# Feature vectors stored once, samples innermost, in a recommendation tower

## The diff under test

`fixed_t`, the two buffers `feats` and VectorE's copies between them go. One array `feats` holds all vectors as [128 partitions, 27 slots, 512 samples]. The dense vectors are loaded into it, ScalarE's copies of table products and of transposed groups write it with neighbouring samples side by side, and a pair product reads its sample's 27 values, as weights and as moving operand, with a step of 512 words. The waits that guarded the buffers go too, and `y_row` stands in a part of `distance`.

```diff
--- before.py
+++ after.py
@@ -137,8 +137,7 @@
         ids_bc = sb("ids_bc", [CHUNK_ROWS, BUFFERS, BATCH], I32)
         distance = sb("distance", [CHUNK_ROWS, ACT_CHUNKS, BATCH])
         onehot = sb("onehot", [CHUNK_ROWS, BUFFERS, CHUNKS, BATCH], F32R)
-        fixed_t = sb("fixed_t", [P, FIXED, BATCH])
-        feats = [sb(f"feats_{b}", [P, P * SLOTS]) for b in "ab"]
+        feats = sb("feats", [P, SLOTS, BATCH])
         z = sb("z", [P, TILES, KTILES, P])
         w1 = sb("w1", [P, KTILES, NEURONS_1])
         w2_sb = sb("w2_sb", [P, NT_1, NEURONS_2])
@@ -147,9 +146,9 @@
         mask_sb = sb("mask_sb", [P, KTILES], I32)
         h1 = sb("h1", [P, NT_1, P])
         h2 = sb("h2", [P, NT_2, P])
-        y_row = sb("y_row", [1, BATCH])
         warm_up = sb("warm_up", [1, 2])
 
+        y_row = distance[0:1, 0, :]
         identity = const_sb[:, 0:P]
         row_id = const_sb[0:CHUNK_ROWS, P:P + CHUNKS]
         minus_row_id = const_sb[0:CHUNK_ROWS, P + CHUNKS:P + 2 * CHUNKS]
@@ -188,7 +187,6 @@
         rows_landed = [[sem(f"rows_{t}_{g}") for g in range(len(GROUPS))] for t in range(TILES)]
         turned_full = sem("turned_full")
         turned_read = sem("turned_read")
-        feats_fixed = sem("feats_fixed")
         gram_unit = sem("gram_unit")
         z_copied = sem("z_copied")
         z_merged = sem("z_merged")
@@ -207,7 +205,7 @@
 
         def slots(t, first, count):
 
-            return feats[t % 2][:, :].rearrange("p (s f) -> p f s", f=SLOTS)[:, first:first + count, :]
+            return feats[:, first:first + count, t * P:(t + 1) * P]
 
         def column_view(t, q, j, first_col):
 
@@ -255,7 +253,7 @@
             sp.wait_ge(w1_more_cleared, 1)
             for strip, kts in DENSE_STRIPS:
                 sp.dma_start(w1_more[strip, kts, :], w1_second[strip, kts, :]).then_inc(w1_loaded, 16)
-            sp.dma_start(fixed_t[:, 0, :], dense_t).then_inc(dense_loaded, 16)
+            sp.dma_start(feats[:, 0, :], dense_t).then_inc(dense_loaded, 16)
             sp.dma_start(mask_sb[:, :], pair_mask).then_inc(mask_loaded, 16)
             for strip, kts in DENSE_STRIPS:
                 sp.dma_start(z[strip, :, kts, :], dense_rows[strip, :, kts, :]).then_inc(z_dense, 16)
@@ -317,7 +315,7 @@
                     last.then_inc(turned_full, 1)
 
             def pairs(t, units=range(UNITS), interleaved=False):
-                pe.wait_ge(feats_fixed, (4 if t < 2 else t + 3))
+                pe.wait_ge(dense_loaded, 16)
                 pe.wait_ge(turned_read, (t + 1) * len(GROUPS))
                 if t < 2:
                     for b in range(BUFFERS):
@@ -331,7 +329,7 @@
                         k, column = divmod(i, PER_BANK)
                         for j in group:
                             sample = UNIT_SAMPLES * j + i
-                            vectors = feats[t % 2][:, sample * SLOTS:(sample + 1) * SLOTS]
+                            vectors = feats[:, :, t * P + sample]
                             last = pe.matmul(
                                 gram[STRIP * j:STRIP * j + SLOTS, 2 * (t % 2) + k,
                                      column * SLOTS:(column + 1) * SLOTS],
@@ -441,14 +439,12 @@
 
             def copy_product(v, b):
                 act.wait_ge(product_done[b], v + 2)
-                act.activation(fixed_t[:, bass.ds(BUFFERS * v + b + 1, 1), :], gram[:, b, :].unsqueeze(1), ACT.Copy
+                act.activation(feats[:, bass.ds(BUFFERS * v + b + 1, 1), :], gram[:, b, :].unsqueeze(1), ACT.Copy
                                ).then_inc(product_copied[b], 1)
 
             def copy_turned(t, groups):
                 for g in groups:
                     n = t * len(GROUPS) + g
-                    if t >= 2:
-                        act.wait_ge(gram_unit, (t - 1) * UNITS)
                     act.wait_ge(turned_full, n + 1)
                     first = FIXED + GATHERED.index(GROUPS[g][0])
                     act.activation(slots(t, first, len(GROUPS[g])), turned[n % 2][:, 0:len(GROUPS[g]), :], ACT.Copy
@@ -540,12 +536,6 @@
                 dve.tensor_tensor(table_lo[:, b], table_raw[:, b], table_hi[:, b].bitcast(F32), ALU.subtract
                                   ).then_inc(lo_done[b], 1)
 
-            def fixed_slots(t, first, count):
-                if t >= 2:
-                    dve.wait_ge(gram_unit, (t - 1) * UNITS)
-                dve.tensor_copy(slots(t, first, count), fixed_t[:, first:first + count, t * P:(t + 1) * P]
-                                ).then_inc(feats_fixed, 1)
-
             def merge_columns(t):
                 for j in range(UNITS):
                     dve.wait_ge(z_copied, t * UNITS + j + 1)
@@ -573,20 +563,10 @@
 
             dve.wait_ge(w1_loaded, 16 * (1 + len(DENSE_STRIPS)))
             dve.tensor_tensor(w1[:, :, :], w1[:, :, :], w1_more, ALU.add).then_inc(w1_summed, 1)
-            dve.wait_ge(dense_loaded, 16)
-            for b in range(BUFFERS):
-                dve.wait_ge(product_copied[b], ROUNDS + (b < BUFFERS - 1))
-            fixed_slots(0, 0, FIXED - 1)
-            fixed_slots(1, 0, FIXED - 1)
-            dve.wait_ge(product_copied[BUFFERS - 1], ROUNDS + 1)
-            fixed_slots(0, FIXED - 1, 1)
-            fixed_slots(1, FIXED - 1, 1)
             dve.wait_ge(mask_loaded, 16)
             dve.wait_ge(params_loaded, 16)
             merge_columns(0)
-            fixed_slots(2, 0, FIXED)
             merge_columns(1)
-            fixed_slots(3, 0, FIXED)
             relu_1(0)
             relu_2(0)
             relu_1(1)
```

## The program it belongs to

```python
e = jnp.stack([tbl_0[ids[:, 0]], ..., tbl_25[ids[:, 25]]], axis=1)      # 512 x 26 x 128
combined = jnp.concatenate([dense[:, None, :], e], axis=1)              # 512 x 27 x 128
interactions = jnp.einsum('bfd,bgd->bfg', combined, combined)
iu, ju = jnp.triu_indices(27, k=1)
z = jnp.concatenate([dense, interactions[:, iu, ju]], axis=1)
h = jnp.concatenate([z, dense], axis=1)
h = jnp.maximum(h @ W_top1 + b_top1, 0.0)                               # 607 -> 512
h = jnp.maximum(h @ W_top2 + b_top2, 0.0)                               # 512 -> 256
y = h @ W_top3                                                          # 256 -> 1
```

## The kernel as it stood

| what | before |
|---|---|
| time, median of 3 runs | 130.72 us (129.93 to 130.92) |
| the profiled execution, first to last instruction (span) | 127.1 us |
| TensorE matmul busy | 104.5 us, 82% of the span |
| GpSimd busy | 79.8 us, 63% |
| ScalarE busy | 75.5 us, 59% |
| VectorE busy | 65.1 us, 51% |
| mean granted TensorE clock | 0.960 |
| the pair products' share of the chain that ended last | 23% of the span |

### One profiled run, no edit

The page is one execution under the profiler, slowest core; times in us unless marked ns, Lnnn a source line. Parts: engine busy times, 40 slices in busy tenths (PEclk is TensorE's granted clock), DMA queues, the critical chain, the costliest instruction groups (busy, mean ns, idle before and its releaser), DMA issues.

```text
span 127.1 us, 3559 instructions
## 1 busy us (share of the span) xinstructions
PE 104.5 (82%) x1444; PEld 86.7 (68%) x1444; DVE 65.1 (51%) x148; ACT 75.5 (59%) x156; POOL 79.8 (63%) x72
## 2 busy tenths in 40 slices
PE   0004999999999998992599999998999894999992
PEld 0003776646556885471589999997999773998890
DVE  4106797596698592929403698920246320066211
ACT  4036697596698999929046666287167736355111
POOL 1878888888888888888777887878787720000000
PEclk9999999999999999999559999999999999599999
DMA  2996478576486999742121202112121210000000
GB/s 54 244 237 180 150 218 234 156 209 231 136 231 206 260 246 229 249 133 92 41 67 44 67 26 67 41 41 67 41 67 46 62 41 0 5 5 5 0 0 1
DMA packets 6218, 14.08 MB, mean 111 GB/s; under 512 B 1963, under 2 KB 2387, under 8 KB 6056
## 3 DMA queue, kind: packets, MB, share of 16 engines
q1 hardware_dynamic: 4028, 9.41, 26.5%
q0 software_dynamic: 2176, 4.46, 12.7%
HBM read 13.87 MB, written 0.00 MB: 109 GB/s over the span
## 4 chain that ended last, share of the span: by engine, by line
PE 43%; DMA 31%; DVE 10%; SPq 6%; issue 5%; ACT 4%; DVEq 0%; ACTq 0%
PE gram L335 23%; DMA ids_bc<-ids_onehot_dram 19%; PE gram L348 12%; DMA rows<-w_second_dram 11%; PE layer L361 4%; DVE onehot L537 3%; PE turned L316 3%; DVE z L555 2%; DVE table_lo L540 2%; ACT z L461 2%; SPq L239 2%; SPq L240 2%; PE layer L370 1%; ACT feats_b L454 1%; DVE feats_a L546 1%
## 5 line engine op out<-in xcount | busy, mean ns | idle before, releaser
L278 POOL DMA_INDIRECT rows<-tbl_dram,ids_sb x68 | 79.6, 1171 | 22.8 <-issue 20.4
L301 PE MATMUL gram<-onehot,table_hi 125*128 125x512 f32 x72 | 24.2, 461 | 12.2 <-DVE onehot L537 11.3
L537 DVE TENSOR_SCALAR onehot<-ids_bc,const_sb 125x512 fp32r<-125x512 int32 x54 | 23.0, 493 | 17.5 <-DMA ids_bc<-ids_onehot_dram 17.5
L555 DVE COPY_PREDICATED z<-mask_sb,gram 27x128 f32<-27x128 int32 (+1 forms) x64 | 17.8, 278 | 21.2 <-ACT z L461 19.9
L301 PEld LDWEIGHTS gram<-onehot,table_hi 125*128 125x128 f32 x72 | 13.8, 200 | 20.2 <-DVE onehot L537 17.1
L461 ACT ACTIVATE z<-gram 27x128 f32<-27x128 f32 (+1 forms) x64 | 16.3, 255 | 18.3 <-PE gram L335 17.7
L305 PE MATMUL gram<-onehot,table_lo 125*128 125x512 f32 x72 | 19.0, 407 | 0.8 <-DVE table_lo L540 0.8
L435 ACT ACTIVATE distance<-ids_bc,const_sb 125x512 f32<-125x512 int32 x18 | 12.1, 722 | 9.4 <-DMA ids_bc<-ids_onehot_dram 7.4
L305 PEld LDWEIGHTS gram<-onehot,table_lo 125*128 125x128 f32 x72 | 13.3, 192 | 6.4 <-DVE table_lo L540 3.7
L335 PE MATMUL gram<-feats_a 128*27 128x27 f32 x512 | 14.1, 193 | 3.1 <-DVE feats_b L546 3.1
L335 PEld LDWEIGHTS gram<-feats_a 128*27 128x27 f32 x512 | 13.7, 110 | 3.9 <-DVE feats_b L546 3.3
(11 more groups left out here) (21 smaller groups left out, 53.1 us busy)
## 6 DMA issues: line engine op xcount, KB each, us to landing
table_raw<-small_tables_dram SPq DMA_DIRECT2D x9, 448.0 KB
ids_bc<-ids_onehot_dram SPq DMA_DIRECT2D x9, 250.0 KB
rows<-tbl_dram,ids_sb POOLq DMA_INDIRECT x68, 5.1
w<-w_first_dram SPq DMA_DIRECT2D x1, 1024.0 KB
w_sb<-w_dram SPq DMA_DIRECT2D x1, 512.0 KB, 13.1
table_raw<-small_tables_dram SPq DMA_DIRECT2D x9, 52.0 KB
fixed_t<-dense_t_dram SPq DMA_DIRECT2D x1, 256.0 KB, 14.5
rows<-w_second_dram SPq DMA_DIRECT2D x1, 128.0 KB
```

Source lines behind the costliest of these rows:

```text
L278: pool.indirect_dma_start(rows[:, t, n, :], None, tables[f], bass.IndirectOffsetOnAxis(ap=ids_sb[:, t, n:n + 1], axis=0),).then_inc(rows_l ...
L301: pe.matmul(gram[:, b, :], table_hi[:, b, c, :], onehot[:, b, c, :], start=(c == 0), stop=False)
L537: dve.tensor_scalar(onehot[:, b, c, :], ids_bc[:, b, :], row_id[:, c:c + 1], None, ALU.is_equal).then_inc(dve_onehot[b], 1)
L555: last = dve.copy_predicated(z_view(t, q, j), mask, column_view(t, q, j, 0))
```

## Timing with the edit

The edit cost 18.5% of the run time.

The change made the kernel slower: a median of 155.5 us (151.99 to 156.98, five runs) against 130.92 us (129.93 to 134.48, five runs). The ratio is put at 1.185, with a 95% interval of 1.138 to 1.232. The profiled execution spans 149.9 us against 127.1 us.

A forecast was written before the change was run, and what follows sets the result against it. The prediction took the kernel to run table by table until the pair products, then to be bound by TensorE's chain. Savings of 3.0, 1 and 1.5 us summed to 5.5 us, the scattered step mostly hidden: 125.2 us, range 122.5 to 145.

The forecast's parts named there:

- the read path has a factor of two in hand: Pair products' operand reads: 0.95 ns a word against 0.48 in a 512-wide product, so the 512-word step is mostly hidden.
- the sum: Whole kernel: 3.0 us, 1 us and 1.5 us less make 5.5 us less, with nothing added for scattered reads.
- the other outcome: Pair products: scattered reads cost twice per word, 50 ns an instruction, 22 us more, near 147 us; slower at all: 0.40.
- The wait for VectorE's copies: Before the first 32 samples' products: TensorE's 3.05 us idle goes, inputs ready near 59 us, about 3.0 us less.
- The granted clock: First 64 product instructions, at clock 0.50: a shorter pause may keep the clock, up to 1.4 us less, counted as 1.
- The stretch in which TensorE waits for ScalarE's copies: Tiles 2 and 3: scattered copies of turned groups, 1249 ns against 576 ns for row copies, worth an estimated 1.5 us.
- The cap by the gathers: Tile 3: GpSimd's last gather, at 101.94 us, limits the gain, less so if VectorE's copies stop delaying it.

## Review

### Why the prediction was wrong

The cause of the slowdown is the pair product itself. With its 27 weights and 27 moving values a step of 512 words apart, an instruction takes 58.5 ns; with neighbouring words it takes 26.3 to 26.8 ns. With both operands read from neighbouring words, and everything else of the change kept, the kernel took 123.34 us in place of 155.5. So the read costs 30 to 32 us, and the rest of the change gives back 6 to 7 us against the kernel before, 130.67 us in the same series.

- **The step that failed: "the read path has a factor of two in hand".** The prediction set 0.95 ns a word in a 27-wide product beside 0.48 ns a word in a 512-wide one, and took the difference for slack that would hide most of the scattered read, so that the sum put its price at nothing. But the 0.48 ns had been measured on neighbouring words only. A pace on neighbouring words says nothing of a pace on single ones. Scattered, a word takes 58.5 / 27 = 2.17 ns by the same count. The count itself left out the weights, which each instruction loads as well: with them the narrow product has 54 words in 25.7 ns, 0.48 ns a word, and the wide one 512 + 128 in 0.25 us, 0.39 ns a word. Counted so, the factor in hand was 1.2 even on neighbouring words.
- **The profile held a warning.** ScalarE's copy with scattered writes took 1249 ns, one of the same size with neighbouring writes 576 ns, and it took 596 ns once the change had made its writes neighbouring. The prediction priced this as a gain and named the same factor for TensorE only as the other outcome, at 147 us, which its own range up to 145 us did not reach. That outcome came, and dearer: not 50 but 58.5 ns an instruction, over some 900 instructions that run one after another 8 us more. The excess over 50 ns goes with the step of 512 words: at 513 words an instruction took 51.3 ns and the kernel 148.06 us. That ScalarE's factor of two came so near to TensorE's may be luck; no run shows that the two have one cause.
- **Both operands pay.** Scattered weights alone gave 46.8 ns, a scattered moving operand alone 46.0 ns, both 58.5 ns. That the weight load is a separate instruction, listed as overlapping the product, did not make its read free: with neighbouring words in both it was 26.3 ns.
- **Where it begins.** A unit of 64 instructions took 1.87 us at a step of one word (4 bytes), about 1.8 at two, about 2.4 at three, and 3.16 at four; at 511 it was still 3.21. The Trainium skill, in Advanced Engine Details and Errata, section SBUF Cachelines, has 16-byte lines in SBUF, the memory that holds these operands, and wants at least two hits on a line to hide its latency. The units agree with that: two words apart, two fall on a 16-byte line and nothing is lost; three apart, two of every four share a line, and the unit lies about midway; four apart, each has its own line, and the price is that of 8, 32 and 511 words. That the line is the reason was not tested apart from the step.
- **The gains were judged right.** The wait for VectorE's copies, 3.05 us, went, and the products began 3.3 us earlier, 2.6 us in the kernel with neighbouring words (predicted 3.0). The granted clock stayed at 1.00 where it had been 0.50, and with neighbouring words the first 64 instructions took 1.87 us in place of 3.19, so 1.3 us (predicted 1.0). The stretch in which TensorE waits for ScalarE's copies, from the end of the second tile's products to the last tile's first, became 1.5 us shorter with neighbouring words, 27.1 us in place of 28.6 (predicted 1.5). All gains together were 6 to 7 us (predicted 5.5). One of them the prediction did not have: the last tile's products took 8.36 us before, at a mean granted clock of 0.80, and 6.96 us with neighbouring words, at 1.00.
- **The cap by the gathers did not bind.** The prediction held that GpSimd's last gather limits what the last tile can gain. It started at 99.27 us in place of 101.94, and the last tile's products at 123.00. With neighbouring words they started at 100.98 us, and the chain that ended last went through no gather there either.

Nor is 2.17 ns the best pace at which TensorE read scattered words. In the kernel after, 128 instructions of two units that alternate, product by product, took 4.04 us, 31.6 ns each at the full step of 512 words; the next 128, one unit after the other, took 7.75 us. Neighbouring words show the same half, 2.00 us and 3.56 us.

What stays open: how the two scattered reads share the way into TensorE, since 20 ns and 20 ns make 32 ns together; why alternating units take half the time, and why they save less where both read the same words (6.34 us for 128 such instructions at the same step); and what it is in steps of 64, 128 and 512 words that adds the second part, about 0.5 us a unit over the 3.2 us at 8, 32, 511 and 513.

### What to carry to other kernels

Before a copy that makes an operand's words neighbouring is taken away, price the operand's read at its new step, over every instruction that reads it: here the copies cost 6 to 7 us and the scattered reads 30 to 32. A pace shown by wide products on neighbouring words is no evidence for a scattered operand; one unit of products with a changed step measures it. Where a step can't be avoided, one word of padding that keeps it off a power of two is worth a try: here it took 155.5 us to 148.06. Letting two groups of products alternate is worth a try as well: here 128 such instructions took 4.04 us and not 7.75.

### What was not expected of the hardware

The pace of the scattered products did not follow TensorE's clock. Stretches of the last tile in the kernel after, pair products alone (length, PE and PEld busy with counts, granted clock, DMA):

```profile
126.00:129.00 3.00, 3.00 (x56) 3.00 (x55) 0.61 0.00 0
...
132.00:135.00 3.00, 3.00 (x56) 3.00 (x55) 1.00 0.00 0
```

The first had a mean granted clock of 0.61, so a good part of it at 1.2 GHz, the second 1.00, so 2.4 GHz throughout. Both count 56 instructions in 3.00 us, those that reach over an edge included. The ends of the tile's four units, at which ScalarE's copies of their blocks start, tell the same (timeline of ScalarE in the kernel after):

```profile
127.13 1.04 ACT L457 ACTIVATE z<-gram 27x128 f32<-27x128 f32 x4 [4.23 <-PE gram L333]
130.82 1.05 ACT L457 ACTIVATE z<-gram 27x128 f32<-27x128 f32 x4 [2.64 <-PE gram L333]
134.51 1.06 ACT L457 ACTIVATE z<-gram 27x128 f32<-27x128 f32 x4 [2.65 <-PE gram L333]
138.21 1.06 ACT L457 ACTIVATE z<-gram 27x128 f32<-27x128 f32 x4 [2.64 <-PE gram L333]
```

They lie 3.69, 3.69 and 3.70 us apart, though the clock was low for a good part of the first of these three units and full in the last. With neighbouring words the pace falls with the clock: 64 instructions took 3.19 us at 0.50 in the kernel before and 1.87 us at 1.00 in the kernel after with both operands read from neighbouring words. Moreover, no DMA moved anything in the two stretches, and the last tile's 59 ns an instruction (15.18 us for 256) is the 58.5 ns of the 448 beside the gathers, at a DMA share of 0.21: it is not a matter of traffic by others.
